# The index part of a graph kernel's loading stage set ahead of its weight part

**Profiler page.** One profiled execution on the slowest core, in us unless ns is written; L12 is line 12 of the kernel. 1 busy time (PEld: TensorE's weight loads), 2 busy tenths in 40 slices (PEclk: granted clock), 3 DMA queues, 4 the chain that ended last, 5 costly groups with the idle time before them and its releaser, 6 DMA issues. The chain is left out here.

```text
span 12658.6 us, 183055 instructions
## 1 busy us (share of the span) xinstructions
PE 7334.3 (58%) x43635; PEld 6831.3 (54%) x43636; DVE 5838.7 (46%) x20462; ACT 2000.5 (16%) x5247; POOL 8363.7 (66%) x9109
## 2 busy tenths in 40 slices
PE   1577777763333335333333566666664777777767
PEld 1466667643333335333333566666662777777767
DVE  5677777763222223322222432222244555555544
ACT  0011111110000000000000011111101444444433
POOL 0377777717777774777777467777751777777761
PEclk7667666675555555555555577777777777777778
DMA  1222222201111111111111122222212222222253
GB/s 15 58 63 63 63 63 63 63 19 27 27 27 27 27 27 25 27 27 27 27 27 27 22 53 53 53 52 53 53 35 67 53 53 53 53 53 53 53 45 23
DMA packets 832748, 536.71 MB, mean 42 GB/s; under 512 B 512698, under 2 KB 654312, under 8 KB 830827
## 3 DMA queue, kind: packets, MB, share of 16 engines
q0 software_dynamic: 279040, 233.47, 12.4%
q1 hardware_dynamic: 552954, 295.63, 9.0%
HBM read 439.75 MB, written 88.35 MB: 42 GB/s over the span
## 5 line engine op out<-in xcount | busy, mean ns | idle before, releaser
L1971 POOL DMA_INDIRECT att_got<-rows,att_idx x2064 | 1967.4, 953 | 596.7 <-issue 546.3
L950 POOL DMA_INDIRECT src_table<-l_row_window,l_at x1664 | 1595.4, 959 | 549.2 <-issue 471.9
L1275 POOL DMA_INDIRECT l_got<-rows,l_window x1664 | 1572.1, 945 | 503.7 <-issue 502.9
L1275 POOL DMA_INDIRECT l1a_ring<-rows,l1a_window x1664 | 1571.8, 945 | 503.8 <-issue 502.0
L1275 POOL DMA_INDIRECT l1b_ring<-rows,l1b_window x1664 | 1571.8, 945 | 503.7 <-issue 499.5
L1326 PE MATMUL l1a_total<-l1a_ring,l1a_onehot 128*128 x3520 | 807.4, 421 | 1344.2 <-DMA l1a_ring<-rows,l1a_window 1340.4
L1326 PE MATMUL l1b_total<-l1b_ring,l1b_onehot 128*128 x3520 | 807.4, 421 | 1333.8 <-DMA l1b_ring<-rows,l1b_window 1330.4
L1326 PEld LDWEIGHTS l1a_total<-l1a_ring,l1a_onehot 128*128 128x128 f32 x3520 | 767.2, 330 | 1384.4 <-issue 1384.4
L1326 PEld LDWEIGHTS l1b_total<-l1b_ring,l1b_onehot 128*128 128x128 f32 x3520 | 767.2, 330 | 1373.9 <-issue 1373.9
L1350 DVE TENSOR_TENSOR l_onehot<-dst_local,l_iota 128x1024 f32<-128x1024 f32 x220 | 268.4, 1220 | 1272.5 <-PE l_total L1326 1272.1
L1350 DVE TENSOR_TENSOR l1a_onehot<-dst_local,l1a_iota 128x1024 f32<-128x1024 f32 x220 | 268.5, 1221 | 1262.3 <-PE l1a_total L1326 1261.8
(11 more groups left out here) (402 smaller groups left out, 14432.0 us busy)
## 6 DMA issues: line engine op xcount, KB each, us to landing
att_Tt<-T SPq DMA_DIRECT2D x2064, 32.5 KB
ea<-l_made SPq DMA_DIRECT2D x208, 256.0 KB
l_attr<-ea SPq DMA_DIRECT2D x208, 256.0 KB
l_ring<-in_edge_attr_dram SPq DMA_DIRECT2D x207, 256.0 KB
att_got<-rows,att_idx POOLq DMA_INDIRECT x2064
src_table<-l_row_window,l_at POOLq DMA_INDIRECT x1664
l1a_ring<-rows,l1a_window POOLq DMA_INDIRECT x1664, 2.5
l1b_ring<-rows,l1b_window POOLq DMA_INDIRECT x1664, 2.4
```

The source lines that it names most:

```text
L950: pool.indirect_dma_start(src_table, bass.IndirectOffsetOnAxis(ap=at[r % 2][:, t:t + 1], axis=0), row_window[r // HALF][:, r % HALF * J + ...
L1275: pool.indirect_dma_start(to(r)[:, t, 0:D], None, rows, bass.IndirectOffsetOnAxis(ap=at, axis=0)).then_inc(arrived[r % GB], 16)
L1971: pool.indirect_dma_start(got[k][:, t, 0:D], None, rows, bass.IndirectOffsetOnAxis(ap=idx[k][:, t:t + 1], axis=0)).then_inc(gathered[k], 16)
```

**Timings so far.**

| | before |
|---|---|
| median of three | 12659.81 us |
| profiled execution, its own time | 12660.33 us |
| span of the profiled execution | 12658.6 us |
| mean granted TensorE clock | 0.659 |
| TensorE busy | 7334.3 us |
| VectorE busy | 5838.7 us |
| GpSimd busy | 8363.7 us |
| first instruction of the loading stage on VectorE | 330.20 us |
| last instruction of the loading stage on VectorE ends | 456.66 us |

**Computes.**

```python
x = _layernorm(x + _L0_gnn_ref(x, edge_index, edge_attr_64, ...))         # edge sum by dst, 3-layer MLP
x = _layernorm(x + _L1_gnn_ref(x, edge_index, ...))                       # two SAGE convolutions
x = _layernorm(x + _L2_gnn_ref(x, edge_index, edge_attr_64, batch0, ...)) # messages, graph norm
x = _layernorm(x + _L3_gnn_ref(x, node_vec, src, dst, ...))               # attention, 4 heads

def _sage_conv(h, src, dst, W_l, b_l, W_r):
    summed = jax.ops.segment_sum(h[src], dst, num_segments=n)
    cnt = jax.ops.segment_sum(jnp.ones_like(dst, dtype=h.dtype), dst, num_segments=n)
    agg = summed / jnp.maximum(cnt, 1.0)[:, None]
    return agg @ W_l.T + b_l + h @ W_r.T

# attention, per head
scores = jnp.einsum('ehd,ehd->eh', Q[src], K[tgt]) / sqrt_d
```

**Change tried.** The index part goes into the first block, the weight part into a second one behind it. The three index lines are loaded right after the order tiles, on a semaphore of their own, and the other loads (`X`, weights, `influence`) follow; the wait for all of these moves to the second block. SyncE issues the two line stores behind the loads. VectorE tests the flag `unsorted` and waits for the order tiles and the lines itself. Only the last tile of `X` is cleared. The bodies of both parts stay as they were.

```diff
@@ first block @@
-        n_loads = 2 + 4 + 5 + 6 + 4 + 1 + len(ROWS) + 6 + 1 + 2
+        n_loads = 2 + 1 + 5 + 6 + 4 + 1 + len(ROWS) + 6 + 1 + 2
...
             def _(sp):
                 sp.wait_ge(order_loaded, 6 * 16)
+                for to, frm in ((s["pair_bucket"], pair_bucket), (s["pair_slot"], pair_slot), (tile_line, pair_tile)):
+                    sp.dma_start(to[:], frm.unsqueeze(0)).then_inc(lines_stored, 16)
                 load(s["X"][:, 0:NT - 1, :], a["x"][0:(NT - 1) * P, :].rearrange("(t p) f -> p t f", p=P))
                 load(s["X"][0:last, NT - 1, :], a["x"][(NT - 1) * P:N, :])
-                load(s["pair_bucket"][:], pair_bucket.unsqueeze(0))
-                load(s["pair_slot"][:], pair_slot.unsqueeze(0))
-                load(tile_line[:], pair_tile.unsqueeze(0))
...
                 load(s["influence"][0:last, NT - 1:NT], a["node_vec"][(NT - 1) * P:N].unsqueeze(1))
-                sp.wait_ge(loaded, 16 * n_loads)
+                sp.wait_ge(line_step, LINE_STEPS)
+                for k in range(2):
+                    sp.dma_start(src_lines[k].rearrange("(k r p) -> r k p", r=P, p=P), lines[:, k]).then_inc(lines_stored, 16)
+                sp.wait_ge(lines_stored, 5 * 16)
...
             def _(pe):
                 pe.wait_ge(made, 5)
-                pe.wait_ge(loaded, 16 * n_loads)
-                for i in range(4):
-                    pe.transpose(flip[i][0:D, 0:D], raw[:, i, :], s["ident"][0:D, 0:D]).then_inc(transposed, 1)
...
+                for w, (n, to) in enumerate((("src", wide), ("edge", local), ("dst", wide))):
+                    pe.wait_ge(floats_ready, 4)
...
             def _(dve):
-                c.inc(dve.memset(s["X"][:], 0.0))
+                c.inc(dve.memset(s["X"][:, NT - 1, :], 0.0))
...
                 dve.tensor_scalar(s["line_ids"][32:48, :], s["line_ids"][32:48, :], -32.0, None, ALU.add)
-                dve.wait_ge(transposed, 4 + 3 * HEADS)
...
+                cleared_early.append(c.n)
+                flag = load_flag(dve, unsorted, "unsorted_at_order")
+                with dve.If_eq(flag, 0):
+                    dve.wait_ge(order_loaded, 6 * 16)
+                with dve.Else():
+                    dve.wait_ge(order_loaded, 3 * BLOCKS * 16)
+                dve.wait_ge(lines_stored, 3 * 16)
@@ second block @@
+            def _(sp):
+                sp.wait_ge(loaded, 16 * n_loads)
...
+            def _(pe):
+                pe.wait_ge(made, 5)
+                pe.wait_ge(loaded, 16 * n_loads)
+                for i in range(4):
+                    pe.transpose(flip[i][0:D, 0:D], raw[:, i, :], s["ident"][0:D, 0:D]).then_inc(transposed, 1)
...
+            def _(dve):
+                c = Count(cleared)
+                c.n = cleared_early[0]
+                dve.wait_ge(transposed, 4 + 3 * HEADS)
```

More of the change, by code:

```diff
@@ L573, in load_shared @@
         TAIL = E - (FULL + REST) * P
+        BANKS = 4
+        CW = PAIRS // BANKS
+        windows = [range(max(0, j * CW - BY_DST.buckets) // P, min(TILES - 1, j * CW + CW - 1) // P + 1) for j in range(BANKS)]
+        here = [tmp(f"here{j}", [P, max(len(w) for w in windows), CW]) for j in range(2)]
+        lines = tmp("lines", [P, 2, BLOCKS, P], BF16)
+        floats_ready = sem("floats_ready")
+        line_step = sem("line_step")
+        lines_stored = sem("lines_stored")
+        order_turned = sem("order_turned")
+        tables_ready = sem("tables_ready")
+        tiles_spread = sem("tiles_spread")
+        here_ready = sem("here_ready")
+        locals_ready = sem("locals_ready")
+        LINE_STEPS = 5
+        cleared_early = []
         with nc.Block() as block, ExitStack() as banks:
-            flip = [banks.enter_context(nc.psum_tensor(f"shared_flip{i}", [P, 512], F32)) for i in range(4)]
-            flip_k = [banks.enter_context(nc.psum_tensor(f"shared_flipk{i}", [D, 512], F32)) for i in range(3)]
-            both = banks.enter_context(nc.psum_tensor("shared_both", [D + 1, HEADS, 128], F32))
+            wide = [banks.enter_context(nc.psum_tensor(f"shared_wide{j}", [P, 512], F32)) for j in range(BANKS)]
+            local = [banks.enter_context(nc.psum_tensor(f"shared_local{j}", [P, 512], F32)) for j in range(BANKS)]
             @block.sync
@@ L640, in _ @@
                 pe.wait_ge(made, 5)
-                pe.wait_ge(loaded, 16 * n_loads)
-                for i in range(4):
-                    pe.transpose(flip[i][0:D, 0:D], raw[:, i, :], s["ident"][0:D, 0:D]).then_inc(transposed, 1)
-                for i, w in enumerate((s["Wq"], s["Wk"], Wv)):
-                    for h in range(HEADS):
-                        pe.matmul(flip_k[i][:, h * 128:h * 128 + D + 1], w[:, h * D:(h + 1) * D], s["ident"][0:D + 1, 0:D + 1], start=True, stop=True).then_inc(transposed, 1)
@@ L755, in _ @@
             def _(dve):
+                c = Count(cleared)
+                c.inc(dve.memset(order["src"][:], NPAD))
+                c.inc(dve.memset(order["dst"][:], NPAD))
+                c.inc(dve.memset(order["edge"][:], 0))
+                c.inc(dve.memset(s["X"][:, NT - 1, :], 0.0))
+                c.inc(dve.memset(s["influence"][:], 0.0))
+                c.inc(dve.memset(s["We"][:], 0.0))
+                c.inc(dve.memset(s["Wm"][:], 0.0))
+                c.inc(dve.memset(s["ln_eps"][:], LN_EPS))
+                c.inc(dve.memset(s["src_start"][:], 0.0))
+                c.inc(dve.memset(minus_width[:], -float(BY_DST.width)))
+                c.inc(dve.memset(s["Wqk"][:], 0.0))
+                c.inc(dve.memset(s["Wvo"][:], 0.0))
+                dve.wait_ge(made, 5)
+                c.inc(dve.tensor_copy(s["iota_row"][:], iota_i[:]))
+                c.inc(dve.tensor_copy(tile_ids[:], tile_ids_i[:]))
+                c.inc(dve.tensor_copy(s["iota_b"][:], iota_i[:, 0:32]))
+                c.wait(dve)
+                c.inc(dve.tensor_copy(s["line_ids"][:], tile_ids[:, 0:1]))
+                c.wait(dve)
+                dve.tensor_scalar(s["line_ids"][32:48, :], s["line_ids"][32:48, :], -32.0, None, ALU.add)
+                cleared_early.append(c.n)
[5 more added lines that the diff above has]
+                dve.wait_ge(lines_stored, 3 * 16)
                 spare = order["edge"]
@@ L763, in _ @@
                 f.wait(dve)
-                c = Count(line_step)
-                c.inc(dve.tensor_scalar(spare[:], order["src"][:], BY_SRC.shift + 4, None, ALU.logical_shift_right))
-                c.wait(dve)
-                c.inc(dve.tensor_copy(lines[:, 0], spare[:]))
-                c.wait(dve)
-                c.inc(dve.tensor_scalar(spare[:], order["src"][:], BY_SRC.shift, None, ALU.logical_shift_right))
-                c.wait(dve)
-                c.inc(dve.tensor_scalar(spare[:], spare[:], LO - 1, None, ALU.bitwise_and))
-                c.wait(dve)
-                c.inc(dve.tensor_copy(lines[:, 1], spare[:]))
-                c.wait(dve)
-                assert c.n == LINE_STEPS
+                l = Count(line_step)
+                l.inc(dve.tensor_scalar(spare[:], order["src"][:], BY_SRC.shift + 4, None, ALU.logical_shift_right))
+                l.wait(dve)
+                l.inc(dve.tensor_copy(lines[:, 0], spare[:]))
+                l.wait(dve)
+                l.inc(dve.tensor_scalar(spare[:], order["src"][:], BY_SRC.shift, None, ALU.logical_shift_right))
+                l.wait(dve)
+                l.inc(dve.tensor_scalar(spare[:], spare[:], LO - 1, None, ALU.bitwise_and))
+                l.wait(dve)
+                l.inc(dve.tensor_copy(lines[:, 1], spare[:]))
+                l.wait(dve)
+                assert l.n == LINE_STEPS
                 t = Count(tables_ready)
@@ L813, in _ @@
                 t.wait(dve)
+        with nc.Block() as block, ExitStack() as banks:
+            flip = [banks.enter_context(nc.psum_tensor(f"shared_flip{i}", [P, 512], F32)) for i in range(4)]
+            flip_k = [banks.enter_context(nc.psum_tensor(f"shared_flipk{i}", [D, 512], F32)) for i in range(3)]
+            both = banks.enter_context(nc.psum_tensor("shared_both", [D + 1, HEADS, 128], F32))
+            @block.sync
+            def _(sp):
+                sp.wait_ge(loaded, 16 * n_loads)
+            @block.tensor
+            def _(pe):
[3 more added lines that the diff above has]
+                    pe.transpose(flip[i][0:D, 0:D], raw[:, i, :], s["ident"][0:D, 0:D]).then_inc(transposed, 1)
+                for i, w in enumerate((s["Wq"], s["Wk"], Wv)):
+                    for h in range(HEADS):
+                        pe.matmul(flip_k[i][:, h * 128:h * 128 + D + 1], w[:, h * D:(h + 1) * D], s["ident"][0:D + 1, 0:D + 1], start=True, stop=True).then_inc(transposed, 1)
+                pe.wait_ge(cleared, 16 + 3 * HEADS)
+                for h in range(HEADS):
+                    pe.matmul(both[:, h, 0:D + 1], turned[0][:, h, :], turned[1][:, h, :], start=True, stop=True).then_inc(transposed, 1)
+                for h in range(HEADS):
```

(37 more changed lines are left out.)

**Predicted.** The prediction took one serial loading stage as the bound, its index part queued needlessly behind loads. Index part to 396.5 us, 0.5 us block end and 14.8 us weight part end it near 412, saving 45 us: 12,616 us (12,598 to 12,635).

**Effect.** Change in run time: -0.35%.

| | before | after |
|---|---|---|
| median, six executions each | 12660.09 us | 12616.97 us |
| lowest to highest | 12645.75 to 12671.51 us | 12609.93 to 12632.46 us |
| profiled execution, its own time | 12660.33 us | 12617.56 us |
| span of the profiled execution | 12658.6 us | 12615.8 us |
| loading stage, first to last VectorE instruction | 330.20 to 456.66 us | 328.19 to 408.18 us |

The ratio is 0.9965, with a 95% interval from 0.9955 to 0.9975: the kernel became faster by 43.1 us. The stage shrank by 46.5 us.

The account below looks back on a forecast made before the run.

Parts of the forecast that it names:

- Where the time was to be found: Loading stage: index part (46.6 us) waits behind loads and weight part without needing them; VectorE idles 54.8 us.
- The stage's sum: Loading stage: its end moves from 456.7 to about 412 us, 45 us saved on the path.
- The clear: Start of the loading stage: clearing one tile of X in place of 98 takes 5.3 us out ahead of all loads.
- The last load: SyncE's loads: the last moves from 394.8 to about 389.5 us and hides under the index part.
- The index part's start: VectorE: order tiles in at about 346.7 us, an estimated 3 us for lines and flag, start at about 350.
- A slower index part under the loads: Index part: TensorE work after long idle, with DMA traffic beside it; losing 5 to 15 us would be no surprise.
- The line stores behind the loads: End of SyncE's queue: two stores issued by about 389 us should land before VectorE is done.
- The weight part unchanged at 14.8 us: End of the loading stage: the weight part, with TensorE's share, keeps its 14.8 us.
- The later stages at the same length: After the loading stage: the later 12,200 us do the same work.
- The rival, a lower TensorE clock in all later stages: Behind the loading stage: 1% lower clock returns up to 73 us, about 12,690 us; chance of any slower kernel 0.01.
- The whole: Whole kernel: 12,616 us, between 12,598 and 12,635; chance 0.93 of faster by over 0.2%.

**Why the prediction was right.**

The main cause of the measured 43.1 us is overlap: of the 46.5 us by which the stage became shorter it gives 40.8, and the short clear the other 5.6. The index part, 46.9 us of VectorE and TensorE work that needs only the edge order and three short lines, runs while SyncE issues the other loads, where it had run after them and after the weight part. With the same code made to wait for the loads the kernel took 12641.21 us, a ratio of 0.9994 [0.9985, 1.0004] to the kernel before measured beside it (12647.61 us), and the stage 120.8 us in place of 80.0. With the new order but all of X cleared it took 12610.7 us, a ratio of 0.9969 [0.9956, 0.9981]; with the short clear alone in the old order 12642.69 us, a ratio of 0.9996.

- **Where the time was to be found: right.** The prediction read the stage as two independent parts in series, with VectorE idle for 54.8 us over the loads. After the change this idle time is 10.9 and 4.1 us, and the stage takes 80.0 us in place of 126.5.
- **The stage's sum: right, 45 us forecast, 46.5 measured.** The stage was to run until 412 us and ends at 408.2. 2.0 us of that difference arose ahead of the stage, whose first instruction came at 328.19 in place of 330.20 us.
- **The clear: slightly under-sized.** It was put at the memset's 5.3 us. The first load moved up by 6.5 us, from 12.5 to 6.1 us into the stage, in the kernel with the short clear alone: a gap of 1.26 us ahead of the long memset went with it.
- **The last load: about 389.5 us forecast, a little sooner.** In the run in which VectorE waited for all loads the last one was in at 387.1 us, 58.4 us into the stage in place of 64.6, and so under the index part as forecast.
- **The index part's start: about 350 us forecast, 345.81 measured.** Beside those 1.2 us and the 2.0 us ahead of the stage, the three lines were in within 2.4 us of the start of their issue at 343.44 us, where an estimated 3 us had been allowed for them and the flag.
- **A slower index part under the loads: did not come.** Five to fifteen microseconds were held possible. It took 46.9 us beside the loads, 47.0 us when it was made to wait for them, 46.55 us before.
- **The line stores behind the loads: right, but tight.** They were to be issued by about 389 us and land in time. Their issue ended at 386.5 us and they landed at 390.6, 2.1 us ahead of VectorE's end at 392.7. With one load more behind the others SyncE's queue became 8.4 us longer and the stage grew by 6.3 us, which is 8.4 less those 2.1.
- **The weight part unchanged at 14.8 us: right,** 393.37 to 408.18 us.
- **The later stages at the same length: right within a few microseconds.** From the end of the loading stage to the end of the span it took 12201.9 us before and 12207.6 after. Of these 5.7 us, 4.7 lie in the stage that follows, which took 2181.5 us before and 2186.2 after; in four more kernels, both orders among them, it took 2181.8 to 2183.7 us. No cause was sought, since six executions of one kernel lie over 20 us apart; three of the four have the new order, so the order alone does not explain it. This, less the 2.0 us ahead of the stage, is the difference between the stage's 46.5 us and the span's 42.8.
- **The rival, a lower TensorE clock in all later stages that would cost up to 73 us: did not come.** The mean granted clock was 0.659 in the profiled execution before and 0.663 in that after, and 0.653 to 0.663 over the six executions after.
- **The whole, 12,616 us forecast and 12616.97 measured: closer than the sum earns.** In the profiled executions the stage gave 1.5 us more than the forecast's 45, its first instruction came 2.0 us earlier, and the later stages took 5.7 us more, so that the misses cancel in part; and the kernel before alone spreads over 26 us.

**What to carry to other kernels.**

Where an engine waits long for the last of many loads, ask which work needs only the first ones, and put that ahead of the wait; the gain is bounded by that work (here 46.9 us) and by the time between the first loads' landing and the last's (from 17.6 to 58.4 us into the stage, or 40.8, which is what the stage lost when the wait was put back). Issue the loads that open such work first, on a semaphore of their own. Then look at what has come to stand behind the loads in the same queue, such as a store that the block's end needs: here it had 2.1 us to spare, and of one more load's 8.4 us the stage paid 6.3.

**What the runs showed of the hardware.**

**The same instructions at either clock.** The index part took 45.0 us in the kernel with the short clear alone and 45.1 in that with the new order alone, but 46.55 before and 46.9 after. VectorE's work is equal; what differs is TensorE's granted clock. The same eight matmuls that spread the tile line, in TensorE's timeline of the kernel after and then of the kernel with the short clear alone:

```profile
364.44 6.23 PE L666 MATMUL shared_wide<-shared_tile_line,ones 1*128 1x440 f32 x8 [2.18 <-DVE src_rows L736]
```

```profile
421.48 4.53 PE L747 MATMUL shared_wide<-shared_tile_line,ones 1*128 1x440 f32 x8 [2.18 <-DVE src_rows L789]
```

The granted clock by stretch (stretch, its length, busy us of PE, PEld, DVE, ACT and POOL, clock, DMA share, GB/s). First the kernel after: the eight matmuls, those behind them, the end of the index part, the weight part. Then the eight matmuls with the short clear alone. Then the new order alone: the eight matmuls, and the start and the middle of the weight part:

```profile
364.40:370.60 6.20, 6.16 (x9) 2.49 (x9) 4.29 (x8) 0.00 (x0) 0.00 (x0) 0.50 0.10 19
376.00:390.00 14.00, 14.00 (x35) 6.15 (x36) 11.03 (x15) 0.00 (x0) 0.00 (x0) 1.00 0.82 71
391.00:392.00 1.00, 0.00 (x0) 0.00 (x0) 1.00 (x3) 0.00 (x0) 0.00 (x0) 1.00 0.00 0
392.00:393.00 1.00, 0.00 (x0) 0.00 (x0) 0.70 (x2) 0.00 (x0) 0.00 (x0) 0.52 0.00 0
393.00:401.00 8.00, 5.41 (x44) 4.90 (x44) 2.09 (x14) 0.00 (x0) 0.00 (x0) 0.50 0.00 0
```

```profile
421.50:426.00 4.50, 4.50 (x9) 1.73 (x9) 3.48 (x6) 0.00 (x0) 0.00 (x0) 0.69 0.00 0
```

```profile
371.60:376.70 5.10, 5.07 (x9) 2.02 (x9) 4.03 (x7) 0.00 (x0) 0.00 (x0) 0.62 0.11 23
398.70:400.20 1.50, 1.47 (x23) 1.41 (x24) 0.00 (x0) 0.00 (x0) 0.00 (x0) 0.97 0.00 0
400.20:402.00 1.80, 0.83 (x8) 0.64 (x6) 0.93 (x7) 0.00 (x0) 0.00 (x0) 0.50 0.00 0
```

The eight matmuls took 6.23 us at a mean clock of 0.50, which is 1.2 GHz, 5.11 us at 0.62 and 4.53 us at 0.69. Behind them the kernel after runs at 1.00, which is 2.4 GHz, from 376 to 390 us. Its last matmul of the index part ends at 390.6; the clock is still 1.00 from 391 to 392, then falls, and the weight part has 0.50. With the new order alone the same gap of 2.74 us lies ahead of the weight part, but its first 1.5 us still run at 0.97. These eight matmuls, 1.1 us quicker than in the kernel after, and the eight behind them, 4.67 us in place of 5.38, make up the 1.8 us by which that kernel's index part was shorter. So one to three microseconds of a stage of 80 hang on when the level changes. The Trainium skill, "TensorE: Matmul & The Clock Gate", section "What's actually happening", says that the clock knows two states only and that the moment of the change shifts between runs. The rows agree: stretches within one level have 0.50 or 1.00, the means between lie where the level changes, and of the six profiled kernels of this case the eight matmuls took 6.23 us in four, 5.11 us in one and 4.53 us in one.

**Small loads took their time by their issue, or by the size of their pieces, and not by their bytes.** Three stretches of the kernel after, in the same columns: the issue of X, that of the small loads, and the transfer of the influence vector.

```profile
345.00:359.00 14.00, 5.30 (x26) 5.09 (x26) 12.99 (x17) 0.00 (x0) 0.00 (x0) 0.62 1.02 205
359.00:376.70 17.70, 15.27 (x31) 7.79 (x31) 9.53 (x18) 0.00 (x0) 0.00 (x0) 0.55 0.31 64
378.00:385.00 7.00, 7.00 (x19) 3.25 (x18) 5.19 (x9) 0.00 (x0) 0.00 (x0) 1.00 0.83 6
```

During X the DMA engines are full. For the next 17.7 us they are busy 0.31 of the time, and SyncE issues load after load, most of them at 0.43 to 0.6 us each. That the issue is the limit here is argued from this share, a mean over 16 engines, and not shown. The 49 KB of the influence vector, which its access pattern cuts into pieces of 4 bytes, then keep the engines 0.83 busy at 6 GB/s. The Trainium skill, "DMA: Bandwidth & Descriptors", section "Issuing engines are not separate DMA queues", says that starting transfers from several engines saves only the sequencer's time, "which is usually small relative to the DMA itself". In the 17.7 us of small loads it looks like the larger of the two, by the DMA share of 0.31. Issue from a second engine was not tried.

**A row of SyncE's queue can hold the time of the transfer ahead of it.** The influence vector is two loads, 49 KB in pieces of 4 bytes and then its last 84 values, 0.3 KB. In the kernel after the first was issued in 0.61 us and the second in 7.85:

```profile
376.73 0.61 SPq L596 DMA_DIRECT2D influence<-in_node_vec_dram  x1
377.38 7.85 SPq L596 DMA_DIRECT2D influence<-in_node_vec_dram  x1
```

With the first of them loaded once more its row shows 0.40 us, and the two stores behind it 8.74 in place of 1.25. So the 8.5 us that stand beside the influence vector are the transfer of its small pieces, waited out by what stands next in the queue.
